# Opening of a cross-attention stage: own tokens picked by a product on TensorE, first self values moved, self maximum and sum moved

## The chip, the cores and the metric

The kernel runs on the 8 cores of one Trainium2 chip. Each core has TensorE (matrix products and transposes into PSUM; PE in the rows, PEld for its weight loads), VectorE (DVE), ScalarE (ACT), GpSimd (POOL) and SyncE (SP, which issues the DMAs here). The engines run their own instruction lists in order and meet through semaphores. The metric is device microseconds (us) of the slowest of the 8 cores. No core talks to another; each reads its inputs from HBM.

## The reference

Four batches of 256 tokens of width 256 pass through one decoder layer: a gated linear attention, then a block with self- and cross-attention over 1601 context rows, then a quantised feed-forward, each followed by a residual and a layer norm. The middle block, cut to what matters here:

```python
ln_out = _ln(hidden_states, ln_w, ln_b)
q = _ln(_fp8_linear(ln_out, wq, ...)); k = _ln(_fp8_linear(ln_out, wk, ...)); v = _fp8_linear(ln_out, wv, ...)
core = _gqa(q, k, v)                       # self-attention, 8 groups of 2 heads
qx = _ln(_fp8_linear(ln_out, wqx, ...))
kx, vx = split(cond @ w_kv_x.T); kx = _ln(kx)
xout = _gqa(qx, kx, vx)                    # cross-attention, 1601 context rows
out = _fp8_linear(concat(core, xout), wproj, ...)
x = _layernorm(x + out)
```

## The kernel before

Two cores share a batch: both compute all 256 tokens of the first attention (stage one), and from stage two on each computes its own 128 tokens (one of the two token tiles) as queries, with keys and values of all 256. Which tile is the core's own comes as data, `own` (a column of ones and one of zeros), since the program is the same on all cores.

Stage two, `attention_two`, begins at about 128.5 us. Its order of work is written out by hand for each engine, and PSUM places by hand too: `big` uses rotate over three slots of two banks, `small` ones share slot 4, the outputs of the cross-attention have slot 3. A use of a slot waits until the one before it there is released.

In the opening TensorE projects the context in units of four row tiles, `x_projected(f, m)` for group f and unit m (the last unit has 65 rows), three products for each because the operands are split in a high and a low part. ScalarE drains each unit (`x_drained`: square, copy, copy), VectorE sums the squares (`x_stats`, L1152; behind every second unit the scaling L1146), GpSimd takes the roots (`x_roots`). Beside that, VectorE normalises the rows of all tokens (`layernorm_rows`, L125, two operations) into `xn`, picks the own tokens out of the two tiles (`own_tokens`, L1268 and L1270: tile 0 times own[0], plus tile 1 times own[1]), and TensorE turns two tiles and the own one by six transposes (`rows_turned`, L1388). ScalarE scales and rounds them (`inputs_rounded`, first L972), which needs the small constants, VectorE finishes the rounding, and TensorE projects queries and keys (`inputs(0)`, L142).

The small constants come by seven DMAs from SyncE at the stage's start (L844, L846), and behind them SyncE issues the weights of the next group (L688) and the output weights (L858). Before the change the own tile has a semaphore of its own; the other six share one.

The middle: behind the turned queries and keys (`qk_turned`, `qk_split`) TensorE projects the first self values (`first_values`) and the last two units of group 1; ScalarE copies the values (L986) and makes the high part of the next weights (`high_group`, L717), GpSimd their low part (`low_group`, L723, one operation of 3.5 us). VectorE takes the values' low part, picks the own tokens of the residual (`own_tokens` again, L1268), sums two units' squares, and enters the loop over 8 groups. There group g takes the self maximum (L1221), the maxima of the cross scores (L1230), the reciprocal of the self sum (`self_sum`, L1225), on which GpSimd weights the self probabilities (L922) for TensorE's transposes (L1476); then `row_sums`, the next group's statistics (`inputs_stats`, L1199 first). At g = 0 TensorE has nothing else between the cross scores and these transposes.

Of the kernel before, what the change touches and what calls it, by code (L numbers as in the profile page):

```python
# [61 lines left out]
class Slots:  # L62
# [12 lines left out]
    def at(self, *use):  # L75
        return self.psum[self.place[use][0]]
# [51 lines left out]
def rows_normed(which):  # L128
    return sum(LN_TILES[:which + 1])
# [596 lines left out]
def attention_two(nc, sem, x_res, x_own, c, w_q, wmean, had, wb, const, nm, dram):  # L726
# [5 lines left out]
    with ExitStack() as ctx:  # L732
# [31 lines left out]
        xn = start[:, 0:3 * D].rearrange("p (t d) -> p t d", t=TT + 1)  # L764
        hT = start[:, 3 * D:6 * D].rearrange("p (k n) -> p k n", k=KD)
        picked, xn_part = start[:, 6 * D:7 * D], start[:, 7 * D:8 * D]
# [4 lines left out]
        names = ("consts_in own_in wp_in wp_hi_done wp_split memsets consts_ready pad_set qk_copied v_hi_done qk_stat qk_eps "  # L771
# [3 lines left out]
                 "ff_done had_in had_copied first_qk")  # L775
# [13 lines left out]
        small("X", 0, 3), small("V", 0), small("X", 1, 3)  # L789
# [52 lines left out]
        @block.sync  # L842
        def _(sp):
            sp.dma_start(own[:], dram["own_tile"]).then_inc(s["own_in"], 16)  # L844
            for n, dst in (("ln_w", lnw), ("ln_b", lnb), ("in_scales", inv), ("ln_params", ln), ("smooth", inv_smooth), ("proj_scales", pscale)):
                sp.dma_start(dst[:], dram[n]).then_inc(s["consts_in"], 16)  # L846
            for g in range(GROUPS):
                if g + 2 < GROUPS:
                    load_group(sp, wb, dram, g + 2)
                elif g == GROUPS - 2:  # L850

                    for part in PARTS:
                        sp.wait_ge(wb["split_" + part], GROUPS - 1)
                    sp.dma_start(had_in, dram["hadamard"]).then_inc(s["had_in"], 16)

                if g:
                    sp.wait_ge(s["wp_split"], g)
                sp.dma_start(wp_raw[:], dram["w_proj"][g]).then_inc(s["wp_in"], 16)  # L858

                if g < 2 * FF_WEIGHTS:  # L860
                    i = g
                    if i == 0:
                        sp.wait_ge(s["rounded"], 10)
                        sp.wait_ge(s["rounded_v"], 5)
                    elif i <= FF_WEIGHTS:
                        sp.wait_ge(s["ff_abs"], i)
                    else:
                        sp.wait_ge(s["ff_done"], i - FF_WEIGHTS)
                    sp.dma_start(ff_raw[:], dram[("w_gate", "w_up", "w_down")[i % 3]]).then_inc(s["ff_in"], 16)

        @block.gpsimd
        def _(pool):
# [37 lines left out]
            scale_group(pool, wb, 1)  # L910
# [3 lines left out]
            x_roots(0, 1)  # L914
            x_roots(1, 0)
# [37 lines left out]
        def _(act):  # L953
# [12 lines left out]
            def inputs_rounded():  # L966

                sl.wait_full(act, "HT")
                act.wait_ge(s["consts_ready"], 1)
                for n, (src, y, first) in enumerate(((slice(T, NX), y_own, 0), (slice(0, T), y_all, 2))):  # L970
                    for kd in range(KD):
                        last = act.activation(hT[:, kd, src], flat(at("HT"))[:, kd * NX + src.start:kd * NX + src.stop], ACT.Identity, bias=lnb[:, kd:kd + 1], scale=lnw[:, kd:kd + 1])  # L972
# [105 lines left out]
            qk_turned(0)  # L1078
            first_values_copied()
            high_group(act, wb, 1, "own")  # L1080
            x_drained(1, 2)
            x_drained(1, 3)
# [59 lines left out]
        def _(dve):  # L1142
# [123 lines left out]
            def own_tokens(n, tiles, part, out):  # L1266

                dve.tensor_scalar(part, tiles[:, 0], own[:, 0:1], 1.0, ALU.mult, ALU.mult).then_inc(s["part_ready"], 1)  # L1268
                dve.wait_ge(s["part_ready"], n + 1)
                dve.scalar_tensor_tensor(out=out, in0=tiles[:, 1], scalar=own[:, 1:2], in1=part, op0=ALU.mult, op1=ALU.add).then_inc(s["own_ready"], 1)  # L1270
# [17 lines left out]
            x_stats(0, 0)  # L1288
            layernorm_rows(dve, nm, LN_INNER, xn, x_res, mv, rstd)
            dve.wait_ge(nm["normed"], rows_normed(LN_INNER))  # L1290
            dve.wait_ge(s["own_in"], 16)
            own_tokens(0, xn, xn_part, xn[:, TT])
            dve.wait_ge(s["consts_in"], 16 * 6)
# [28 lines left out]
            first_values_low()  # L1322
            own_tokens(1, x_res, picked, x_own[:, 0])
            x_stats(1, 2)
            x_stats(1, 3)
            for g in range(GROUPS):
                f, more, project = g + 1, g + 1 < GROUPS, 0 < g < GROUPS - 1
                self_max(g)
                row_max(g, 0, 0)
                row_max(g, 0, 1)  # L1330
                row_max_joined(g, 0)
                self_sum(g)
# [10 lines left out]
                row_sums(g)  # L1343
                if more:
                    inputs_stats(f)
# [7 lines left out]
                if g:  # L1353
                    output_added(g - 1)
# [23 lines left out]
        def _(pe):  # L1378
# [3 lines left out]
            def rows_turned():  # L1382

                pe.wait_ge(s["own_ready"], 1)
                sl.wait_free(pe, "HT")
                for kd in range(KD):
                    for t in range(TT + 1):
                        m = pe.transpose(flat(at("HT"))[:, (kd * (TT + 1) + t) * P:(kd * (TT + 1) + t + 1) * P], xn[:, t, kd * P:(kd + 1) * P], ident[:])  # L1388
                sl.filled(m, "HT")
# [149 lines left out]
            first_values()  # L1539
            x_projected(1, 2)  # L1540
            x_projected(1, 3)
            pe.wait_ge(s["pad_set"], 1)
# [350 lines left out]
```

## Time and profile before

| | us |
|---|---|
| median of 3 runs (lowest, highest) | 443.81 (442.52, 446.92) |
| profiled execution, device time | 443.36 |
| its span on the slowest core, core 0 | 441.6 |
| stage one, stage two, feed-forward on core 0 | to about 128, to about 413, to the end |

Of core 0's span TensorE is busy 386.3 us (87%), VectorE 296.9 (67%), ScalarE 251.8 (57%), GpSimd 228.3 (52%).

A row of the timeline gives the start and the duration in us, the engine, the line of the kernel, the operation, out<-in by the program's names, the shapes and how many records stand in the row; in brackets is how long the engine was idle before it and what ended that. Times count from the first instruction of the span, on each core by itself. Buffers that share memory carry one name: `probs_cross` is also the rows `xn`, `ff_raw` also the rounding's scratch. A matrix product that the text calls a record is one pass; its end is modelled, and the next one starts before it. In the DMA rows the last number is the time from issue to landing.

### The profile page before, as it was taken

To read this page: it belongs to the slowest core of one execution; us is meant where nothing else is said; L and a number is where in the kernel's file an instruction comes from. 1 tells how busy PE (TensorE), PEld (TensorE's weight loads), DVE (VectorE), ACT (ScalarE), POOL (GpSimd) and SP (SyncE) were. 2 spreads that over 40 slices of the span, in tenths; PEclk is the share of its full clock that TensorE was granted. 3 is DMA by queue.
4 is the path that set the end of the run, shared out by engine and by line. 5 is a ranking of instruction groups with operands and counts; after the bars stand their busy time and mean duration, and the time that the engine had idled before them with its cause. 6 is when DMAs were issued, how large, how long until landed. Compare 5 with 4: busy or idle time off the path is not lost. (4 is left out here: it accounts for less than half of the span.)

```text
span 441.6 us, 6951 instructions; the slowest of 8 cores (436.4 to 441.6 us)
## 1 busy us (share of the span) xinstructions
PE 386.3 (87%) x2604; PEld 351.1 (80%) x2604; DVE 296.9 (67%) x610; ACT 251.8 (57%) x449; POOL 228.3 (52%) x225
## 2 busy tenths in 40 slices
PE   3998999997786988999999897999999999989482
PEld 3997888986776887889889797989889889878241
DVE  2366758697657977759769767469669666762553
ACT  3528173624318354778678576667868777674032
POOL 1526748274805446587647557437737633732130
PEclk9999999999879697799999998999999999999786
DMA  8822444210004032008008017001421301010000
GB/s 229 265 80 75 153 159 160 81 49 0 1 3 144 1 101 91 0 1 240 1 10 230 0 36 203 2 2 47 143 49 49 120 6 44 0 41 8 1 0 13
DMA packets 7377, 31.35 MB, mean 71 GB/s; under 512 B 2096, under 2 KB 2224, under 8 KB 5040
## 3 DMA queue, kind: packets, MB, share of 16 engines
q1 hardware_dynamic: 7344, 30.91, 22.7%
q8 instruction: 21, 0.34, 0.3%
q14 instruction: 12, 0.10, 0.1%
HBM read 30.77 MB, written 0.13 MB: 70 GB/s over the span
## 5 line engine op out<-in xcount | busy, mean ns | idle before, releaser
L135 PE MATMUL b_slot<-wb_hi,ctx_features_hi 128*128 128x256 f32 (+1 forms) x208 | 62.3, 300 | 1.4 <-PEq L152 1.0
L136 PE MATMUL b_slot<-wb_lo,ctx_features_hi 128*128 128x256 f32 (+1 forms) x208 | 59.9, 288 | 0.0
L137 PE MATMUL b_slot<-wb_hi,ctx_features_lo 128*128 128x256 f32 (+1 forms) x208 | 59.4, 285 | 0.0
L1513 PE MATMUL b_slot<-pT,vx 128*128 128x256 f32 (+1 forms) x208 | 50.7, 383 | 1.2 <-ACT rsum_rows L1066 1.0
L723 POOL TENSOR_TENSOR wb_lo<-wb_raw,wb_hi 128x1536 fp32r<-128x1536 f32 (+1 forms) x16 | 39.3, 2461 | 19.4 <-ACT wb_hi L717 17.3
L1513 PEld LDWEIGHTS b_slot<-pT,vx 128*128 128x128 f32 (+1 forms) x208 | 37.7, 190 | 6.3 <-issue 1.4
L135 PEld LDWEIGHTS b_slot<-wb_hi,ctx_features_hi 128*128 128x128 f32 (+1 forms) x208 | 39.9, 192 | 1.9 <-issue 1.2
L1023 ACT ACTIVATE probs_cross<-b_slot,mxx 128x1024 f32<-128x1024 f32 (+1 forms) x32 | 29.4, 926 | 19.7 <-DVE mxx L1234 19.7
L1230 DVE TENSOR_REDUCE mxp<-b_slot 128x1 f32<-128x1024 f32 (+1 forms) x32 | 30.8, 984 | 14.0 <-PE b_slot L137 14.0
L136 PEld LDWEIGHTS b_slot<-wb_lo,ctx_features_hi 128*128 128x128 f32 (+1 forms) x208 | 39.7, 191 | 0.5
L137 PEld LDWEIGHTS b_slot<-wb_hi,ctx_features_lo 128*128 128x128 f32 (+1 forms) x208 | 39.8, 191 | 0.0
L888 POOL TENSOR_TENSOR rx<-ssq,neg_half 128x8 f32<-128x8 f32 (+1 forms) x16 | 23.4, 1465 | 27.1 <-DVE ssq L1146 26.7
L962 ACT ACTIVATE kx_sq<-b_slot 128x512 f32<-128x512 f32 (+1 forms) x32 | 16.5, 517 | 35.4 <-PE b_slot L137 35.4
L1038 ACT ACTIVATE pT<-b_slot 128x1024 f32<-128x1024 f32 (+1 forms) x32 | 26.9, 865 | 10.6 <-PE b_slot L1497 10.5
L1160 DVE TENSOR_TENSOR kx_raw<-kx_raw,rx 128x1024 f32<-128x1024 f32 (+2 forms) x24 | 24.4, 1042 | 12.1 <-POOL rx L888 12.1
L135 PE MATMUL b_slot<-kx_hi,qk_hi 128*128 128x512 f32 x64 | 24.9, 389 | 3.9 <-DVE qk_lo L1217 3.8
L1497 PE MATMUL b_slot<-ident,probs_cross 128*128 128x128 f32 (+1 forms) x208 | 27.8, 281 | 0.0
L270 POOL TENSOR_TENSOR w_vg_lo<-vg_raw,w_vg_hi 128x2048 fp32r<-128x2048 f32 x4 | 18.2, 4540 | 17.3 <-ACT w_vg_hi L314 17.3
L696 POOL TENSOR_SCALAR wb_raw<-wb_raw,head_scale 128x256 f32<-128x256 f32 (+1 forms) x64 | 27.1, 443 | 0.0
L1497 PEld LDWEIGHTS b_slot<-ident,probs_cross 128*128 128x128 f32 (+1 forms) x208 | 24.9, 145 | 1.7
L1152 DVE TENSOR_REDUCE ssq<-kx_sq 128x4 f32<-128x512 f32 (+1 forms) x32 | 18.0, 577 | 11.2 <-ACT kx_sq L962 11.0
L920 POOL TENSOR_TENSOR wait_carrier<-sms 128x1 f32<-128x1 f32 x8 | 1.5, 193 | 46.3 <-DVE sms L1225 46.3
(318 smaller groups left out, 1233.9 us busy)
## 6 DMA issues: line engine op xcount, KB each, us to landing
wb_raw<-dram_w_group SPq DMA_DIRECT2D x8, 1024.0 KB, 9.4
vg_raw<-dram_abc_vg SPq DMA_DIRECT2D x4, 1024.0 KB, 5.6
wp_raw<-dram_w_proj SPq DMA_DIRECT2D x8, 512.0 KB, 3.6
sqk_raw<-dram_abc_sqk SPq DMA_DIRECT2D x3, 768.0 KB, 4.7
wo_raw<-dram_abc_wo SPq DMA_DIRECT2D x4, 512.0 KB, 3.3
ff_raw<-dram_w_gate SPq DMA_DIRECT2D x2, 1024.0 KB, 6.3
ff_raw<-dram_w_up SPq DMA_DIRECT2D x2, 1024.0 KB, 6.5
ff_raw<-dram_w_down SPq DMA_DIRECT2D x2, 1024.0 KB, 6.8
```

Source lines behind the costliest of these rows:

```text
L135: pe.matmul(out, lh, rh, start=first, stop=False, **kw)
L136: pe.matmul(out, lh, rl, start=False, stop=False, **kw)
L137: return pe.matmul(out, ll, rh, start=False, stop=last, **kw)
L696: last = pool.tensor_scalar(heads, heads, wb["head_scale"][:, kd, j:j + 1], 1.0, ALU.mult, ALU.mult)
L723: pool.tensor_tensor(wb["w"][1][:, :, heads], wb["raw"][g % 2][:, :, heads], wb["w"][0][:, :, heads].bitcast(F32), ALU.subtract).then_inc( ...
L888: pool.tensor_tensor(rx[:, t0:t1], ssq[:, t0:t1], neg_half[:, 0:t1 - t0], ALU.pow).then_inc(s["x_rms"], 1)
L1023: sl.release(act.activation(probs_x[:, n, k0:k1], flat(at("C", g, n, i))[:, 0:k1 - k0], ACT.Exp, bias=mxx[:, n:n + 1], accum_out=smp[:, n, ...
L1038: sl.release(act.activation(pT[m % 2][0:r, 0:n].rearrange("p t n -> p (t n)"), flat(at("T", g, m))[0:r, 0:n * 2 * P], ACT.Copy), "T", g, m)
L1160: last = dve.tensor_tensor(kx_raw[0:r, a:a + n], kx_raw[0:r, a:a + n], rx[0:r, a:a + n].unsqueeze(2).broadcast_to([r, n, P]), ALU.mult)
L1230: dve.tensor_reduce(mxp[:, n, i:i + 1], flat(at("C", g, n, i))[:, 0:k1 - k0], AX.X, ALU.max).then_inc(s["max_part"], 1)
L1497: last = pe.transpose(ps[0:r, (i * HPG + n) * P:(i * HPG + n + 1) * P], probs_x[:, n, t * P:t * P + r], ident[:])
L1513: last = pe.matmul(at("OX", g)[:, 0, 0:2 * P], vx[g % 2][0:r, t], pT[m % 2][0:r, i], start=t == 0, stop=t == CT - 1)
```

## The change

- The own tokens of the normalised rows are no longer picked on VectorE. VectorE multiplies the identity by the two columns of `own` (`own_selection`, two operations of 128x128), ahead of the normalised rows, and TensorE multiplies the rows by these two selections (four f32 products, own tokens turned and picked in one), then turns the two tiles by four transposes into another bank. ScalarE starts on the own tokens when the four products are done.
- The own tile's load counts on the semaphore of the other six, and the selection waits for all seven.
- The own tokens of the residual (`own_tokens`) are picked in group 0 behind `row_sums`, not ahead of the loop.
- `first_values` stands behind units 2 and 3 of group 1 on TensorE, its copy and the high part of the weights behind their drains on ScalarE, and it uses slot 3, that of the cross outputs, in place of slot 4.
- On VectorE the first values' low part and the sums of squares of units 2 and 3 stand behind the self maximum of group 0, and the self sum behind the first row maximum, not behind the first two and their join.
- GpSimd scales the weights of group 1 (`scale_group`, eight operations) behind its second roots, not ahead of the first.

```diff
@@ attention_two: places in the slots and in shared memory @@
-        xn = start[:, 0:3 * D].rearrange("p (t d) -> p t d", t=TT + 1)
+        xn = start[:, 0:TT * D].rearrange("p (t d) -> p t d", t=TT)
...
-        picked, xn_part = start[:, 6 * D:7 * D], start[:, 7 * D:8 * D]
+        select = start[:, 6 * D:7 * D].rearrange("p (t n) -> p t n", t=TT)
...
-        small("X", 0, 3), small("V", 0), small("X", 1, 3)
+        small("X", 0, 3), small("X", 1, 3)
+        order.append((("V", 0), 3))
@@ SyncE @@
-            sp.dma_start(own[:], dram["own_tile"]).then_inc(s["own_in"], 16)
-            for n, dst in (("ln_w", lnw), ("ln_b", lnb), ("in_scales", inv), ("ln_params", ln), ("smooth", inv_smooth), ("proj_scales", pscale)):
+            for n, dst in (("own_tile", own), ("ln_w", lnw), ("ln_b", lnb), ("in_scales", inv), ("ln_params", ln), ("smooth", inv_smooth), ("proj_scales", pscale)):
                 sp.dma_start(dst[:], dram[n]).then_inc(s["consts_in"], 16)
@@ GpSimd @@
             layernorm_root(pool, nm, LN_INNER, mv, rstd, const)
-            scale_group(pool, wb, 1)
             x_roots(0, 0)
             low_group(pool, wb, 1, "ctx")
             qk_roots(0)
             x_roots(0, 1)
+            scale_group(pool, wb, 1)
             x_roots(1, 0)
             low_group(pool, wb, 1, "own")
@@ ScalarE: inputs_rounded, and the order of the opening @@
-                sl.wait_full(act, "HT")
+                act.wait_ge(s["own_turned"], 1)
                 act.wait_ge(s["consts_ready"], 1)
                 for n, (src, y, first) in enumerate(((slice(T, NX), y_own, 0), (slice(0, T), y_all, 2))):
+                    if n:
+                        sl.wait_full(act, "HT")
+                    width = src.stop - src.start
                     for kd in range(KD):
-                        last = act.activation(hT[:, kd, src], flat(at("HT"))[:, kd * NX + src.start:kd * NX + src.stop], ACT.Identity, bias=lnb[:, kd:kd + 1], scale=lnw[:, kd:kd + 1])
+                        last = act.activation(hT[:, kd, src], flat(at("HT"))[:, 512 * n + kd * width:512 * n + (kd + 1) * width], ACT.Identity, bias=lnb[:, kd:kd + 1], scale=lnw[:, kd:kd + 1])
...
             qk_turned(0)
+            x_drained(1, 2)
+            x_drained(1, 3)
             first_values_copied()
             high_group(act, wb, 1, "own")
-            x_drained(1, 2)
-            x_drained(1, 3)
@@ VectorE @@
-            def own_tokens(n, tiles, part, out):
-
-                dve.tensor_scalar(part, tiles[:, 0], own[:, 0:1], 1.0, ALU.mult, ALU.mult).then_inc(s["part_ready"], 1)
-                dve.wait_ge(s["part_ready"], n + 1)
-                dve.scalar_tensor_tensor(out=out, in0=tiles[:, 1], scalar=own[:, 1:2], in1=part, op0=ALU.mult, op1=ALU.add).then_inc(s["own_ready"], 1)
+            def own_tokens():
+
+                dve.tensor_scalar(x_own[:, 0], x_res[:, 0], own[:, 0:1], 1.0, ALU.mult, ALU.mult).then_inc(s["part_ready"], 1)
+                dve.wait_ge(s["part_ready"], 1)
+                dve.scalar_tensor_tensor(out=x_own[:, 0], in0=x_res[:, 1], scalar=own[:, 1:2], in1=x_own[:, 0], op0=ALU.mult, op1=ALU.add).then_inc(s["own_ready"], 1)
+
+            def own_selection():
+
+                dve.wait_ge(s["consts_in"], 16 * 7)
+                for t in range(TT):
+                    last = dve.tensor_scalar(select[:, t], ident[:], own[:, t:t + 1], 1.0, ALU.mult, ALU.mult)
+                last.then_inc(s["own_ready"], 1)
...
             x_stats(0, 0)
+            own_selection()
             layernorm_rows(dve, nm, LN_INNER, xn, x_res, mv, rstd)
-            dve.wait_ge(nm["normed"], rows_normed(LN_INNER))
-            dve.wait_ge(s["own_in"], 16)
-            own_tokens(0, xn, xn_part, xn[:, TT])
-            dve.wait_ge(s["consts_in"], 16 * 6)
             dve.reciprocal(inv[:], inv[:])
...
             qk_split(0)
-            first_values_low()
-            own_tokens(1, x_res, picked, x_own[:, 0])
-            x_stats(1, 2)
-            x_stats(1, 3)
             for g in range(GROUPS):
                 f, more, project = g + 1, g + 1 < GROUPS, 0 < g < GROUPS - 1
                 self_max(g)
+                if g == 0:
+                    first_values_low()
+                    x_stats(1, 2)
+                    x_stats(1, 3)
                 row_max(g, 0, 0)
+                if g == 0:
+                    self_sum(g)
                 row_max(g, 0, 1)
                 row_max_joined(g, 0)
-                self_sum(g)
+                if g:
+                    self_sum(g)
...
                 row_sums(g)
+                if g == 0:
+                    own_tokens()
...
                 if g:
+                    if g == 1:
+                        dve.wait_ge(s["own_ready"], 2)
                     output_added(g - 1)
@@ TensorE @@
                 pe.wait_ge(s["own_ready"], 1)
+                pe.wait_ge(nm["normed"], rows_normed(LN_INNER))
                 sl.wait_free(pe, "HT")
+                ps = flat(at("HT"))
                 for kd in range(KD):
-                    for t in range(TT + 1):
-                        m = pe.transpose(flat(at("HT"))[:, (kd * (TT + 1) + t) * P:(kd * (TT + 1) + t + 1) * P], xn[:, t, kd * P:(kd + 1) * P], ident[:])
+                    for t in range(TT):
+                        m = pe.matmul(ps[:, kd * P:(kd + 1) * P], xn[:, t, kd * P:(kd + 1) * P], select[:, t], start=t == 0, stop=t == TT - 1)
+                m.then_inc(s["own_turned"], 1)
+                for kd in range(KD):
+                    for t in range(TT):
+                        m = pe.transpose(ps[:, 512 + (kd * TT + t) * P:512 + (kd * TT + t + 1) * P], xn[:, t, kd * P:(kd + 1) * P], ident[:])
                 sl.filled(m, "HT")
...
             qk_turned(0)
-            first_values()
             x_projected(1, 2)
             x_projected(1, 3)
+            first_values()
```

## Rows read from the trace of the kernel before

**Rows 1.** Spans and mean granted clock of the cores; the two slowest.

```profile
core 0: 441.6 us, clock 0.941
core 1: 441.4 us, clock 0.953
```

**Rows 2.** Timeline of core 0 in the opening: VectorE twice, TensorE, ScalarE (start, duration, both us).

```profile
132.61 0.68 DVE L1152 TENSOR_REDUCE ssq<-kx_sq 128x4 f32<-128x512 f32 x1
134.61 0.35 DVE L1268 TENSOR_SCALAR probs_cross<-probs_cross,own_tile 128x256 f32<-128x256 f32 x1
135.54 0.88 PE L1388 MATMUL b_slot<-ident,probs_cross 128*128 128x128 f32 x6 [0.96 <-DVE probs_cross L1270]
136.46 0.81 ACT L972 ACTIVATE probs_cross<-b_slot,lnb,lnw 128x128 f32<-128x128 f32 x2 [0.27 <-PE b_slot L1388]
```

**Rows 3.** The same timeline on core 1: SyncE, VectorE twice, ScalarE, TensorE.

```profile
132.83 0.44 SPq L846 DMA_DIRECT2D pscale<-dram_proj_scales  x1
132.86 0.68 DVE L1152 TENSOR_REDUCE ssq<-kx_sq 128x4 f32<-128x512 f32 x1
137.26 0.20 DVE L1294 RECIPROCAL inv_scales<-inv_scales 128x8 f32<-128x8 f32 x1 [1.52 <-DMA pscale<-dram_proj_scales]
138.06 0.81 ACT L972 ACTIVATE probs_cross<-b_slot,lnb,lnw 128x128 f32<-128x128 f32 x2 [1.63 <-DVE ln_params L1299]
142.83 0.36 PE L142 MATMUL b_slot<-wb_hi,xq_own 128*128 128x256 f32 x1 [2.61 <-DVE xq_own L677]
```

**Rows 4.** Last constant's issue on cores 0, 3, 2; its DMA row (us to landing) likewise.

```profile
131.41 0.43 SPq L846 DMA_DIRECT2D pscale<-dram_proj_scales  x1
130.58 0.43 SPq L846 DMA_DIRECT2D pscale<-dram_proj_scales  x1
132.40 0.43 SPq L846 DMA_DIRECT2D pscale<-dram_proj_scales  x1
pscale<-dram_proj_scales SPq DMA_DIRECT2D x1, 1.0 KB, 2.0
pscale<-dram_proj_scales SPq DMA_DIRECT2D x1, 1.0 KB, 1.8
pscale<-dram_proj_scales SPq DMA_DIRECT2D x1, 1.0 KB, 4.5
```

**Rows 5.** Timeline of core 0 in the middle: ScalarE, VectorE, GpSimd, VectorE, TensorE.

```profile
158.72 0.42 ACT L986 ACTIVATE v_self_hi<-b_slot 128x256 fp32r<-128x256 f32 x1
162.24 0.29 ACT L964 ACTIVATE vx<-b_slot 65x128 f32<-65x128 f32 x1
160.63 3.61 DVE L1268 TENSOR_SCALAR probs_cross<-x_res,own_tile 128x256 f32<-128x256 f32 x1
164.28 0.48 DVE L1270 SCALAR_TENSOR_TENSOR x_own<-x_res,own_tile,probs_cross 128x256 f32<-128x256 f32 x1
160.59 3.50 POOL L723 TENSOR_TENSOR wb_lo<-wb_raw,wb_hi 128x1536 fp32r<-128x1536 f32 x1 [1.25 <-ACT wb_hi L717]
168.25 0.16 DVE L1225 RECIPROCAL sms<-sms 128x2 f32<-128x2 f32 x1
169.72 0.63 PE L1476 MATMUL b_slot<-ident,probs_self 128*128 128x128 f32 x4 [2.19 <-POOL probs_self L922]
```

**Rows 6.** Timeline of core 0, later: VectorE's scaling of sums, GpSimd beside it.

```profile
210.53 1.07 DVE L1146 TENSOR_SCALAR ssq<-ssq 128x8 f32<-128x8 f32 x1
210.10 1.48 POOL L878 TENSOR_TENSOR qk_raw<-qk_raw,qk_mv 128x768 f32<-128x768 f32 x1
```

**Rows 7.** Timeline of core 0, stage one: TensorE, one f32 product.

```profile
91.13 0.39 PE L565 MATMUL a_slot<-v,AM 128*128 128x128 f32 x2
```

**Rows 8.** Timeline of core 1, VectorE; windows of core 0 (busy by engine, granted clock).

```profile
178.44 0.42 DVE L1199 TENSOR_TENSOR v_self_lo<-b_slot,v_self_hi 128x256 fp32r<-128x256 f32 x1 [0.18 <-ACT v_self_hi L995]
171.40:176.60 5.20, 5.20 (x26) 5.20 (x26) 3.21 (x8) 1.93 (x4) 4.06 (x9) 0.50 0.00 0
```

**Rows 9.** Page, costliest groups: VectorE's row maxima.

```profile
L1230 DVE TENSOR_REDUCE mxp<-b_slot 128x1 f32<-128x1024 f32 (+1 forms) x32 | 30.8, 984 | 14.0 <-PE b_slot L137 14.0
```

More of the change, by code:

```diff
@@ L769, in attention_two @@
         y_own, e_own = (views(ff_raw[:, c0:c0 + D].bitcast(BF16)) for c0 in (6 * D, 7 * D))
-        names = ("consts_in own_in wp_in wp_hi_done wp_split memsets consts_ready pad_set qk_copied v_hi_done qk_stat qk_eps "
+        names = ("consts_in wp_in wp_hi_done wp_split memsets consts_ready pad_set qk_copied v_hi_done qk_stat qk_eps "
                  "qk_rms qk_centred qk_normed qk_turned q_hi qk_lo x_squared x_copied x_summed x_eps x_rms x_normed kx_hi "
@@ L774, in attention_two @@
                  "rounded_s rounded_x rounded_v part_ready own_ready hT_ready y_ready rounded ff_in ff_abs ff_inv ff_wide "
-                 "ff_done had_in had_copied first_qk")
+                 "ff_done had_in had_copied first_qk own_turned")
         s = {n: sem("b_" + n) for n in names.split()}
```

## The prediction

> **What bounds the kernel now.** I read the spans of the cores first: the time is that of the slowest core, and cores 0 and 1 are nearly level at the top [rows 1]. The profiled execution took 443.36 us by its device time, 1.76 us more than the span of core 0; the median of the runs shown, 443.81, is 0.45 above it. I make the sum against 443.36. Then I read the timelines of the first 60 us of stage two, which begins at about 128.5 us, engine by engine, on core 0 and again on core 1, and last the DMA issues of the cores. The reader should see three things.
>
> First, in the opening on core 0 TensorE stands for the own tokens: its transposes wait 0.96 us for VectorE's L1270, and ScalarE, which has drained the second unit 0.27 us before, starts on them at 136.46 [rows 2].
>
> Second, on core 1 this is not what sets the time. VectorE picks the own tokens early and only then waits 1.52 us for the last small constant load; ScalarE starts at 138.06, and TensorE stands 2.61 us before the first projection [rows 3]. The load is in 4.4 us after its issue on core 1 (132.83 to 137.26) and 4.5 on core 2, against 2.0 on core 0 and 1.8 on core 3 [rows 3, 4]. In both pairs the late one is the core that came second: core 1's issue falls behind core 0's at 131.41, and core 2's at 132.40 behind core 3's at 130.58. Right behind these constants the first core of a pair issues its weights, 1.5 MB by their shapes.
>
> Third, in the middle VectorE's second picking of own tokens (L1268) takes 3.61 us where the same operation took 0.35 in the opening: it starts 0.04 us after GpSimd's 3.50 us low part of the weights (L723) and ends 0.15 us after it. Behind it stand the self maximum, the first row maxima and the self sum (L1225 at 168.25), and TensorE stands 2.19 us for the weighted probabilities [rows 2, 5]. A much smaller operation is held in the same way: one on 8 columns (L1146) takes 1.07 us and ends with GpSimd's subtraction [rows 6].
>
> **The change part by part.**
>
> *Selection on VectorE, at the head.* Two operations of 128x128 come in, ahead of the normalised rows, and wait for all seven constant loads; the two operations on 128x256 go. A selection costs between half of the 0.35 us of L1268 and all of it [rows 2]; I take 0.25, so 0.5 for both. The two rows are operations of L1268's kind and size: 0.7 us.
>
> *Picking on TensorE.* Four f32 products of 128x128 come in and two transposes go. The six transposes, one record each, take 0.88 us: 0.12 from one to the next and about 0.3 for the end of the last [rows 2]. A f32 product is two records [rows 7], so four are 8 steps of 0.12 and an end, 1.0 to 1.2; I take 1.1. Priced like transposes they would be 0.65.
>
> On core 0 the constants are in at 131.41 + 2.0 = 133.4 [rows 4] and VectorE is free at 132.61 + 0.68 = 133.3 [rows 2]: selection to 133.9, rows to 134.6, products to 135.8. ScalarE is free at 136.46 - 0.27 = 136.19 only. Gain 0.25 us and no more, since ScalarE's work on the second unit covers the rest; it would cover 0.4 us of late loads too.
>
> On core 1 VectorE is free at 132.86 + 0.68 = 133.5 and the loads are in at 137.26 [rows 3]. From there 0.5 + 0.7 + 0.1 (a semaphore) + 1.1 gives 139.66 for ScalarE's start, against 138.06: **1.6 us later**. Before, only small operations on the constants stood behind that wait; now the rows and TensorE's products do too. Lower end, with 0.36, 0.7, 0.1 and 0.65: 139.1, or 1.0 later. Upper end, with 0.7 for the selections and twice 0.7 and 1.1 for the rows and products: 141.7, or 3.6 later. Behind the products on TensorE's queue stand units 2 and 3 of the context, but the projection after them needs the rounded own tokens, which come 4.77 us after ScalarE's start (138.06 to 142.83); that path stays last.
>
> *Own tile's load on the common semaphore; GpSimd's scaling behind its second roots.* The loads are the same in the same order. The scaling leaves VectorE's rows alone and now runs beside VectorE's second half of the normalised keys. It is eight short operations, so each of VectorE's two can be held by one of them; nearest is L1146's 1.07 us beside a longer operation [rows 6]. I take nothing; the ends are -0.2 (what the rows gain) and 1.0.
>
> *First values behind the last two units.* Eight records of 128 columns, at 0.12 about 0.9 us, now stand behind the units instead of ahead. ScalarE drains the last unit until 162.24 + 0.29 = 162.53 [rows 5]; that frees the bank of the self scores, so they start 0.9 us earlier. But the copy of the values, at 158.72 now, moves behind that drain, to about 161.6, and ScalarE's high part and GpSimd's low part of the weights hang behind the copy: 1.87 us from the copy to the low part (158.72 to 160.59), then 3.50 [rows 5]. The low part moves to 163.5 to 167.0.
>
> *Self maximum and sum ahead, own tokens away from here.* The 3.61 + 0.48 us of VectorE go [rows 5]. Behind the self maximum, which needs the self scores only, now stand the low values, the last two sums of squares and their scaling L1146, this time on 5 columns. It falls inside the low part, as there is less than 3 us of work ahead of it on VectorE from 162.5 on. By [rows 6] I take it as held until 167.0. The first row maximum takes 0.98 us [rows 9], less a little overlap, and the self sum comes at 167.9, against 168.25 [rows 5]: **0.35 us earlier**. GpSimd is free for it at 167.0, so nothing more is lost there. If the 5 columns pass, the self sum is done before GpSimd is through, and TensorE's transposes start at 168.2 (1.2 behind the low part) instead of 169.72: 1.5 us earlier. No row shows 5 columns beside such a subtraction; 5 is nearer to the 8 that were held than to anything that passed, so I take the hold.
>
> The Trainium skill, Vector Engine (DVE) Microarchitecture Reference, section 5.1, lets an operation with one source in SBUF use both read ports for an odd run too, if source and destination sizes match, and GPSIMD Engine Reference, section Key points, has such operations contend with GpSimd. By that rule 5 columns are held as 8 are, and the sum below stands; were only even runs held, it would be 1.15 us lower.
>
> *Own tokens behind the cross sums.* 0.35 + 0.48 us of VectorE come in ahead of the statistics of the next group [rows 2, 5]. On core 1 VectorE stood only 0.18 us there: 0.65 counts. On core 0 TensorE ran at half clock then (0.50 from 171.4 to 176.6), and its projections set the time: nothing counts [rows 8].
>
> **Sum** for core 1: 441.4 + 1.6 - 0.35 + 0.65 = 443.3 us. Core 0: 441.6 - 0.25, and about 0 in the middle, 441.35. The slowest is then core 1; with the 1.76 outside the span **445.1 us**, 1.7 more than the profiled execution and 1.3 more than the median. About 1% (4.4 us) is what a measurement of this kernel can tell from no change; this is within it.
>
> **Rivals.**
>
> *The 5 columns are not held.* For it: so few columns. Against it: 8 were held for most of 1.07 us [rows 6]. Then the middle gives 1.5 - 0.65 = 0.85 us instead of costing 0.3: 445.1 - 1.15 = 443.9. Chance 0.15.
>
> *The constants are in time* (the other side). The late landings would be accidents of one execution, and the selection would wait for nothing that ScalarE does not cover. For it: two of the four cores shown land in 2 us. Against it: the late one is the second of its pair both times. Core 0 is then the slowest with 441.35: 443.1; with the first rival too about 442. It decides once the last constant is in 0.5 us or less after VectorE asks. Chance 0.15.
>
> The Trainium skill, HBM Reference, Specifications, has the two cores of a pair share the bandwidth of one memory domain. By it the second core's small loads run into its neighbour's weights in every execution, and this rival falls; the trace's two pairs agree.
>
> *TensorE's clock falls while it stands for the selection.* On core 1 it would stand some 3.6 us (VectorE's 3.7 us wait and its 1.2 of selection and rows, less the 1.3 by which TensorE's second unit outlasts VectorE on core 0, 135.54 - 0.96 - 133.29) [rows 2], longer than the 2.19 us after which core 0 went to half clock [rows 5, 8]. Its 30 records for units 2 and 3 would take up to twice as long, some 3.5 us more, and the products 1.1 more; of that the wait for the own tokens covers about 0.7. If half of the stretch is at half clock, 2 us: 447.1; with all of it 449. For it: the longer wait. Against it: the wait of 2.61 us that follows today shrinks, so a fall there may go. Chance 0.2.
>
> **How the numbers follow.** Forecast (late constants on the second cores, 5 columns held, clock as before) 0.5; not held 0.15; in time 0.15; clock 0.2. The likeliest gives 445.1. Downwards the range takes in the not-held and most of the in-time case, to 442.3; upwards the upper ends of the selection's price and of the scaling, and most of the clock case, to 448.0. Slower by over 1% (above 447.8) is about half of the clock case, 0.1; for faster by over 1% (below 438.9) I see no mechanism, 0.02; the rest, 0.88, lies within 1%.
>
> **What would show it.** On the second core of each pair: VectorE's selection behind 2 to 4 us of idle time ended by a constant's DMA, TensorE's first product behind it, and ScalarE's L972 one to two us later than now, counted from the start of the stage. In the middle: L1146 at 2 us or more, ending with GpSimd's L723, and the self sum right behind it and one row maximum. A short L1146, no idle time ahead of the selection, or half clock between 138 and 145 us would each prove a step wrong.

## The result, and the profile after

The changed kernel took 447.82 us (median), the kernel before 444.02 beside it: a ratio of 1.0070, 95% interval 1.0046 to 1.0094, or 3.1 us more. Some executions fall into a slower state, with a lower clock on one die: ratios and intervals leave them out and the medians do not, which is part of why the two medians lie 3.8 us apart. The forecast was 445.1 in a range of 442.3 to 448.0: the direction holds and so does the range, by 0.2 us, but the loss is about twice the 1.3 to 1.7 us that the sum gave. The profiled execution took 448.27 us.

Spans of the cores after (rows 1 has those of before):

```profile
core 1: 437.6 us, clock 0.964
core 2: 437.3 us, clock 0.964
...
core 5: 446.5 us, clock 0.938
...
core 7: 445.1 us, clock 0.942
```

The cores that come second in their pair, by the time at which they issue their last constant (0, 3, 5 and 7 in this execution), have spans of 442.3 to 446.5 us, the other four 437.3 to 440.9. The slowest, core 5, in the opening and in the middle (timeline: start, duration, engine, line; idle time and its releaser in brackets):

```profile
129.66 0.69 DVE L446 TENSOR_TENSOR x_res<-x_res,a_slot 128x512 f32<-128x512 f32 x1 [3.34 <-PE a_slot L137]
...
133.51 0.43 SPq L846 DMA_DIRECT2D pscale<-dram_proj_scales  x1
...
137.61 0.48 DVE L1279 TENSOR_SCALAR probs_cross<-ident,own_tile 128x128 f32<-128x128 f32 x2 [2.32 <-DMA pscale<-dram_proj_scales]
138.01 0.73 DVE L125 TENSOR_SCALAR probs_cross<-x_res,mvB,rstdB 128x256 f32<-128x256 f32 x2
...
138.89 2.05 PE L1404 MATMUL b_slot<-probs_cross 128*128 128x128 f32 x8 [2.31 <-DVE probs_cross L125]
140.73 1.06 PE L1408 MATMUL b_slot<-ident,probs_cross 128*128 128x128 f32 x4
140.97 0.81 ACT L975 ACTIVATE probs_cross<-b_slot,lnb,lnw 128x128 f32<-128x128 f32 x2 [2.78 <-PE b_slot L1404]
...
145.75 0.36 PE L142 MATMUL b_slot<-wb_hi,xq_own 128*128 128x256 f32 x1 [0.18 <-DVE xq_own L677]
...
163.97 0.69 DVE L1220 TENSOR_TENSOR qk_lo<-q_full,qk_hi 128x512 fp32r<-128x512 f32 x1
...
167.67 3.54 POOL L723 TENSOR_TENSOR wb_lo<-wb_raw,wb_hi 128x1536 fp32r<-128x1536 f32 x1 [4.02 <-ACT wb_hi L717]
...
169.02 2.22 DVE L1149 TENSOR_SCALAR ssq<-ssq 128x5 f32<-128x5 f32 x1
...
172.28 0.15 DVE L1228 RECIPROCAL sms<-sms 128x2 f32<-128x2 f32 x1
...
173.75 1.09 PE L1496 MATMUL b_slot<-ident,probs_self 128*128 128x128 f32 x4 [2.82 <-POOL probs_self L922]
...
193.72 0.69 DVE L1220 TENSOR_TENSOR qk_lo<-q_full,qk_hi 128x512 fp32r<-128x512 f32 x1
```

Its windows (length; busy us of PE, PEld, DVE, ACT, POOL; granted clock; DMA):

```profile
138.80:142.20 3.40, 3.31 (x15) 3.34 (x16) 1.31 (x7) 1.20 (x4) 1.64 (x1) 0.50 0.60 241
...
172.90:186.60 13.70, 12.85 (x55) 12.25 (x56) 9.43 (x29) 7.21 (x15) 6.75 (x12) 0.50 0.17 69
```

The opening of core 1, first of its pair:

```profile
127.09 0.69 DVE L446 TENSOR_TENSOR x_res<-x_res,a_slot 128x512 f32<-128x512 f32 x1 [3.26 <-PE a_slot L137]
...
132.69 0.48 DVE L1279 TENSOR_SCALAR probs_cross<-ident,own_tile 128x128 f32<-128x128 f32 x2
133.09 0.73 DVE L125 TENSOR_SCALAR probs_cross<-x_res,mvB,rstdB 128x256 f32<-128x256 f32 x2
133.97 1.13 PE L1404 MATMUL b_slot<-probs_cross 128*128 128x128 f32 x8
...
135.50 0.82 ACT L975 ACTIVATE probs_cross<-b_slot,lnb,lnw 128x128 f32<-128x128 f32 x2
```

On core 5 the selection stands 2.32 us for the last constant. TensorE stands behind it, and its products then run at 0.50 of the clock, the 1.2 GHz level: 2.05 us for the eight records that take 1.13 on core 1. In the middle the scaling of five sums (L1149) takes 2.22 us and ends with GpSimd's low part, TensorE stands 2.82 us for the weighted probabilities, and a second stretch at 0.50 follows, 13.7 us long.

Two stretches make every core comparable with every other, since stage one ends at a different time on each. **A** runs from VectorE's sum of the residual (L446) to ScalarE's first scaled bias (L972 before, L975 here). **B** runs between VectorE's first two splits of the queries (L1217 before, L1220 here). Here A is 140.97 - 129.66 = 11.31 us on core 5 and 135.50 - 127.09 = 8.41 on core 1, and B is 193.72 - 163.97 = 29.75 on core 5. Between A's end and B's start lie 23.0 to 23.2 us on all cores, before and after.

The same marks before, A on core 2 (an ordinary second core, 137.76 - 128.68 = 9.08 us) and B on core 0, whose clock falls (188.59 - 159.69 = 28.90):

```profile
128.68 0.69 DVE L446 TENSOR_TENSOR x_res<-x_res,a_slot 128x512 f32<-128x512 f32 x1 [3.22 <-PE a_slot L137]
...
137.76 0.81 ACT L972 ACTIVATE probs_cross<-b_slot,lnb,lnw 128x128 f32<-128x128 f32 x2 [0.55 <-DVE ln_params L1299]
```

```profile
159.69 0.69 DVE L1217 TENSOR_TENSOR qk_lo<-q_full,qk_hi 128x512 fp32r<-128x512 f32 x1
...
188.59 0.69 DVE L1217 TENSOR_TENSOR qk_lo<-q_full,qk_hi 128x512 fp32r<-128x512 f32 x1
```

| | A, first core of a pair | A, second core | B, clock full | B, cores where it falls |
|---|---|---|---|---|
| before | 8.8 | 8.86, 9.08, 9.15, 10.15 | 27.10 | up to 28.90 |
| after | 8.4 | 10.66, 11.26, 11.28, 11.31 | 27.05 | up to 29.75 |

So an ordinary second core loses 9.1 to 11.3, 2.2 us, in the opening. A core whose clock falls for long behind the weighted probabilities loses another 0.85 (28.90 to 29.75). Together that is 3.05, near the 3.1 us of the result. This adds up rows of different cores in two executions and proves nothing by itself; which edit costs what is for the experiments.

### The profile page after: what moved, and what is told of

Its sections match the earlier page's. It is cut to its first block and busy times, and to the rows that moved or that the text cites. A ratio compares the mean times of both kernels' runs of the same rounds, so it can differ in the third digit from the quotient of the medians.

```text
span 446.5 us, 6964 instructions; the slowest of 8 cores (437.3 to 446.5 us)
## 1 busy us (share of the span) xinstructions
PE 388.1 (87%) x2610; PEld 352.9 (79%) x2610; DVE 294.9 (66%) x610; ACT 252.0 (56%) x449; POOL 228.5 (51%) x225
## 5 line engine op out<-in xcount | busy, mean ns | idle before, releaser
L723 POOL TENSOR_TENSOR wb_lo<-wb_raw,wb_hi 128x1536 fp32r<-128x1536 f32 (+1 forms) x16 | 39.3, 2461 | 23.7 <-ACT wb_hi L717 21.6
L888 POOL TENSOR_TENSOR rx<-ssq,neg_half 128x8 f32<-128x8 f32 (+1 forms) x16 | 22.4, 1402 | 27.6 <-DVE ssq L1149 27.1
L696 POOL TENSOR_SCALAR wb_raw<-wb_raw,head_scale 128x256 f32<-128x256 f32 (+1 forms) x64 | 28.3, 464 | 0.0
L1517 PEld LDWEIGHTS b_slot<-ident,probs_cross 128*128 128x128 f32 (+1 forms) x208 | 25.1, 146 | 2.1 <-issue 0.4
L1014 ACT ACTIVATE kx_hi<-b_slot 128x1024 fp32r<-128x1024 f32 (+1 forms) x16 | 13.4, 839 | 19.3 <-PE b_slot L1469 19.3
```

The source lines that it names most:

```text
L696: last = pool.tensor_scalar(heads, heads, wb["head_scale"][:, kd, j:j + 1], 1.0, ALU.mult, ALU.mult)
L723: pool.tensor_tensor(wb["w"][1][:, :, heads], wb["raw"][g % 2][:, :, heads], wb["w"][0][:, :, heads].bitcast(F32), ALU.subtract).then_inc( ...
L888: pool.tensor_tensor(rx[:, t0:t1], ssq[:, t0:t1], neg_half[:, 0:t1 - t0], ALU.pow).then_inc(s["x_rms"], 1)
L1517: last = pe.transpose(ps[0:r, (i * HPG + n) * P:(i * HPG + n + 1) * P], probs_x[:, n, t * P:t * P + r], ident[:])
```

## The experiments

Each result is the ratio to runs of the kernel before taken beside it, with its 95% interval, and the median time. The experiments ran on three chips, so ratios are compared, not times.

**The wait by itself, taken away (e1) and put into the kernel before (e2).**

```diff
 # e1: changed kernel
-"own_tile" counted on consts_in with the six others
+sp.dma_start(own[:], dram["own_tile"]).then_inc(s["own_ready"], 16)
-    dve.wait_ge(s["consts_in"], 16 * 7)      # in own_selection
+    dve.wait_ge(s["own_ready"], 16)
+dve.wait_ge(s["consts_in"], 16 * 6)          # ahead of the reciprocals
 # e2: kernel before
+dve.wait_ge(s["own_in"], 16)
+dve.wait_ge(s["consts_in"], 16 * 6)
 layernorm_rows(dve, nm, LN_INNER, xn, x_res, mv, rstd)
...
-dve.wait_ge(s["own_in"], 16)
 own_tokens(0, xn, xn_part, xn[:, TT])
-dve.wait_ge(s["consts_in"], 16 * 6)
```

> The changed kernel, but the picking matrices wait for the own tile alone (its load comes first and counts by itself), and the six other constants are waited for ahead of the reciprocals, as in the kernel before. Theory W (the wait for all seven constants, on the later core of each pair, is the price): on the four later cores the first scaled bias of ScalarE starts some 2 us earlier than in the changed kernel (140.3, 139.9, 141.0, 139.6 us after the span's start there), the early cores don't move, TensorE no longer stands long enough ahead of the products to fall to half clock, and the time goes from 447.8 to about 445.3 (444.6 to 446.0). Rival M (the price lies in the new order of the middle): 447.3 to 448.0, whatever the opening does. Rival P (the products and their clock): the constants come in time, but the products still take 2 us each and the time is 447 to 448.

> The kernel before, with one edit: VectorE waits for the own tile and the six other constants ahead of the normalised rows instead of behind them. Theory W: this one wait reproduces most of the loss without any product or new order: the later core of each pair stands about 2 us ahead of the rows, the transposes begin that much later, and the time is 445.3 to 446.5 (1.3 to 2.5 us over the kernel before). Rivals M and P: the wait only moves from one side of the rows to the other, and the time stays within 0.5 us of the kernel before.

e1: 1.0004 (0.9985 to 1.0023), 444.31 us. e2: 1.0069 (1.0054 to 1.0084), 447.38 us. Timeline of e1, core 5:

```profile
135.70 0.47 DVE L1280 TENSOR_SCALAR probs_cross<-ident,own_tile 128x128 f32<-128x128 f32 x2
...
136.97 1.13 PE L1406 MATMUL b_slot<-probs_cross 128*128 128x128 f32 x8
...
138.56 0.82 ACT L976 ACTIVATE probs_cross<-b_slot,lnb,lnw 128x128 f32<-128x128 f32 x2
```

and of e2, core 2, a second core:

```profile
136.35 1.20 DVE L125 TENSOR_SCALAR probs_cross<-x_res,mvB,rstdB 128x256 f32<-128x256 f32 x2 [1.70 <-DMA pscale<-dram_proj_scales]
...
138.51 1.54 PE L1388 MATMUL b_slot<-ident,probs_cross 128*128 128x128 f32 x6 [2.59 <-DVE probs_cross L1270]
...
140.09 0.81 ACT L972 ACTIVATE probs_cross<-b_slot,lnb,lnw 128x128 f32<-128x128 f32 x2 [2.56 <-PE b_slot L1388]
```

Without the wait A falls to 8.4 to 9.2 us on all cores and the whole loss is gone, with every other edit still in, though core 2 of e1 again has a long fall of the clock (B of 29.78). On core 5 A falls from 11.31 to 8.40, by 2.9 us. The wait alone, in the kernel before, brings all of the loss: A is 11.1 on cores 2 and 4, and TensorE's six transposes take 1.54 us instead of 0.88 [rows 2], behind a stand of 2.59. On its two other second cores the stand is 1.40 and 1.41 us, the transposes take 0.88 and A is 9.24. Theory W holds; e1 lies 0.3 us below what it expected, e2 0.9 above.

**The two halves of the change apart (e3, e4).** e3 is the changed kernel with the middle of before (the edits of `V`, `first_values`, `self_sum`, `own_tokens` and `scale_group` taken back); e4 is the kernel before with those edits alone.

> The changed opening alone (selection, products, the wait for all constants); the middle is that of the kernel before: first values copied and subtracted in their old place, own tokens of the residual there, self sum behind the joined maximum, the scaling of the group ahead of the first roots. Theory W: +2.3 to +3.2 us over the kernel before, thus 446.3 to 447.3. Rival M: 0 to +1 us.

> The changed middle alone, on the opening of the kernel before: first values last in the bank, self maximum and sum ahead, own tokens of the residual behind the row sums, scaling of the group behind the roots of the second half. Theory W: 0 to +0.6 us over the kernel before (the self sum gives back 0.25, the own tokens ahead of the statistics cost up to 0.65 where nothing else holds the next group). Rival M: +2 us or more.

e3: 1.0037 (1.0014 to 1.0060), 445.94 us. e4: 0.9996 (0.9983 to 1.0008), 444.24 us. The new order of the middle costs nothing by itself and rival M falls. The opening alone, in the middle of its interval, gives about half of the loss only, 0.4 us under the least that was expected. Its second cores show the same A (10.96 to 12.40), but none of them a long fall of the clock in B (27.10 to 27.23). Whether that is what is missing is not shown: e2 has the whole loss, and its two late cores have no long fall in B either (27.1); there core 4, the slowest, lost 2.7 us by a fall between A and B (25.78 us instead of 23.0). Where the later falls strike differs from core to core, and the intervals of e3 and of the changed kernel overlap.

**The clock under the products (e5).**

```diff
 # rows_turned, changed kernel; the wait for the free slot moves ahead of the loop
+for n in range(20):
+    pe.transpose(ps[:, 512 + (n % 4) * P:512 + (n % 4 + 1) * P], ident[:], ident[:])
 pe.wait_ge(s["own_ready"], 1)
```

> The changed kernel with twenty extra transposes of the unit matrix on TensorE, at 0.12 us each about 2.4 us, into the part of the bank that the row transposes overwrite afterwards; TensorE does them while it would stand for the picking matrices. Theory C (part of the loss is TensorE's clock, which falls because it stands 2.3 us for the selection): on the later cores the eight records of the products take about 1.1 us instead of 2.05, the stretch from the residual's sum (L446) to the first scaled bias shrinks from 11.3 to about 10.3 us, and the time goes from 447.8 to 446 to 447. Rival (the late constants alone): products and stretch stay, and the time stays within 0.4 us of the changed kernel's 447.8. On the early cores the transposes delay the products by up to 1.3 us, which doesn't set the time.

1.0029 (1.0012 to 1.0047), 445.94 us. Core 2, a second core:

```profile
134.59 2.34 PE L1401 MATMUL b_slot<-ident 128*128 128x128 f32 x20
135.97 0.48 DVE L1279 TENSOR_SCALAR probs_cross<-ident,own_tile 128x128 f32<-128x128 f32 x2 [2.50 <-DMA pscale<-dram_proj_scales]
...
137.24 1.13 PE L1406 MATMUL b_slot<-probs_cross 128*128 128x128 f32 x8 [0.31 <-DVE probs_cross L125]
```

The selection still waits 2.50 us, yet the products take 1.13, and A is 10.0 to 10.6 on all cores. Work without use made the kernel some 1.8 us faster than the changed one by the two ratios (1.0029 and 1.0070): the late constants and the clock are two prices of one wait. How they share it is not settled. The intervals (to 1.0047, and from 1.0046) leave 1.8 us wide open; in the rows the products are 0.92 us shorter (2.05 to 1.13) of the 2.9 that the wait costs in A, while the transposes themselves hold A at 10.0 on the first cores.

**The hold in the middle (e6), and the two effects crossed (e11).**

```diff
 # e6 on e1, e11 on the changed kernel
-x_stats(1, 3)
+x_stats(1, 3, False)              # the sums, without L1149
 row_max(g, 0, 0)
 if g == 0:
     self_sum(g)
+    x_variance(1, 1)              # L1149
```

> The changed kernel with the own tile counted alone (as in e1_own_alone) and one edit more: the scaling of the last five sums of squares on VectorE (the operation that ends with GpSimd's low part of the weights) moves behind the self sum. Theory H (it is held by GpSimd, and holds up the first row maximum and the self sum): from the split of the queries to the self sum the changed kernel takes 8.31 us; without the hold 7.2 to 7.4, GpSimd's scaling of the probabilities starts right behind the low part, and the stretch between the first two splits goes from 27.05 to about 26.2 us, where the clock doesn't fall; the time goes 0.5 to 1 us below that of e1_own_alone (444.3), to about 443.5. Rival (the operation is late for reasons of its own, such as its input): the self sum stays at 8.3 and the time at 444.3.

> The changed kernel, wait for all seven constants and all, with one edit: the scaling of the last five sums behind the self sum. Theory: the two effects add; the later cores still need 11.3 us to the first scaled bias, the stretch between the splits is 25.85 us on all cores, with no long fall of the clock behind it, and the time is about 444.5 to 445. Rival (the late opening brings the fall back at another place): 446 or more. If the time comes out at 442, the late constants are not what cost the changed kernel its 3 us.

e6: 0.9936 (0.9916 to 0.9956), 441.52 us; e11: 1.0007 (0.9985 to 1.0030), 444.06 us. Timeline of e6, core 5:

```profile
161.24 0.69 DVE L1221 TENSOR_TENSOR qk_lo<-q_full,qk_hi 128x512 fp32r<-128x512 f32 x1
...
164.92 3.55 POOL L723 TENSOR_TENSOR wb_lo<-wb_raw,wb_hi 128x1536 fp32r<-128x1536 f32 x1 [4.00 <-ACT wb_hi L717]
...
166.16 1.21 DVE L1234 TENSOR_REDUCE mxp<-b_slot 128x1 f32<-128x1024 f32 x1
167.29 0.15 DVE L1229 RECIPROCAL sms<-sms 128x2 f32<-128x2 f32 x1
167.37 1.13 DVE L1150 TENSOR_SCALAR ssq<-ssq 128x5 f32<-128x5 f32 x1
...
169.67 0.63 PE L1499 MATMUL b_slot<-ident,probs_self 128*128 128x128 f32 x4 [1.46 <-POOL probs_self L923]
...
187.09 0.69 DVE L1221 TENSOR_TENSOR qk_lo<-q_full,qk_hi 128x512 fp32r<-128x512 f32 x1
```

The row maximum and the self sum pass beside the low part, while the scaling, now behind them, is held again to its end (168.50 and 168.47). The self sum comes 6.05 us after the split instead of 8.31 (7.2 to 7.4 were expected), TensorE stands 1.46 us instead of 2.82, and B is 187.09 - 161.24 = 25.85. The ratios, crossed:

| | selection waits for the own tile | for all seven |
|---|---|---|
| scaling ahead of the self sum | 1.0004 (e1) | 1.0070 (the change) |
| scaling behind it | 0.9936 (e6) | 1.0007 (e11) |

The wait costs 0.66 and 0.71%, the hold 0.68 and 0.63%: the two add, within the 0.2% or so of each interval. One is what the change brought in, 3.1 us; with that mended and the scaling moved, the rest of the change is 2.8 us faster than the kernel before. I had expected 0.5 to 1 us from the hold. In e11 the four late cores did not come down to the expected 25.85 in B: they stand at 26.5 to 26.6, with a short fall of the clock some 19 us behind the split, the other four at 25.8 to 25.9. A is 11.2 to 11.5 on three of the late cores, as expected, and 9.66 on core 7.

**Three smaller edits on top (e7, e8, e10), and the opening of before under the new middle (e9).** e7 moves `own_tokens()` from behind the row sums to just ahead of the first `output_added`. e8 has e6's and e7's edits and counts the weights, biases and input scales apart, so that ScalarE waits for these three only. e10 is e8 without e7's edit, and with L1149 behind the first joined row maximum. e9 is e4 with e6's edit.

> The changed kernel with the own tile counted alone (as in e1_own_alone) and one edit more: the own tokens of the residual move from behind the first row sums to just ahead of their first use, one group later. Theory: the two operations cost the next group 0.5 to 0.65 us; from the first reciprocal of the row sums to the second split it takes 11.33 us where the clock doesn't fall, and without them 10.75; the time goes to about 443.8. Rival (the wait behind them swallows them): the stretch and the time don't move.

> Everything that the theories ask for together: the own tile counted alone; the weights and biases of the norm and the input scales counted apart, so that ScalarE waits for these three and the last three constants are waited for behind the second sum of squares; the scaling of the last five sums behind the self sum; the own tokens of the residual one group later. Expected where the theories hold: 8.4 us from the residual's sum to the first scaled bias on all cores (before: 8.8, on the later cores 9.1 to 10.1), 7.3 us to the self sum, 25.7 us between the splits, thus 442 us (441 to 443) against 444.0 of the kernel before. If the middle's gains end in a later wait: 443.5 to 444.

> As e8_combined, but with the own tokens of the residual back behind the row sums, and the scaling of the last five sums behind the first joined row maximum instead of behind the self sum. In e6_variance it still took 1.13 us behind the self sum, ending with GpSimd's low part. Theory H: out of GpSimd's shadow it takes some 0.1 us, the first joined maximum and ScalarE's first cross exponentials come 1.0 us earlier, the stretch between the splits goes from 25.85 to between 25.0 and 25.6 us, and the time to about 441 (440.3 to 441.7). Rival (the second scores or GpSimd end last by then): 25.85 and 441.5, no change beside e6_variance.

> The opening of the kernel before (VectorE picks the own tokens, no selection, no product) with the changed middle and the scaling of the last five sums behind the self sum. Theory: the picking by TensorE gains nothing that counts, since ScalarE's work on the second unit covers it; 8.46 us from the residual's sum to the first scaled bias on the early cores (8.40 with the picking), up to 9.2 on the later ones, and 441.5 to 442.3 us, the same as e6_variance (441.5). Rival (the picking carries part of the gain): 443 us or more.

e7: 1.0006 (0.9972 to 1.0040). B is 26.45 and 26.47 on the two cores where the clock stays full, 0.6 less, as expected; the next group gives back 0.2 to 0.3 (32.5 us between row sums instead of 32.3). The time shows nothing, in an interval that a gain of 0.6 us would fit into.
e8: 0.9946 (0.9921 to 0.9971), 441.81 us. A is 8.41 on every core and B 25.27 on six of eight; the time is e6's.
e9: 0.9967 (0.9945 to 0.9989), 442.42 us. A is 8.46 on seven of the eight cores. Its interval overlaps e6's, so what TensorE's picking is worth isn't settled; in A it is 0.06 us.
e10: 0.9951 (0.9925 to 0.9976), 442.23 us. Timeline and window of core 4:

```profile
166.91 0.29 DVE L1153 TENSOR_SCALAR ssq<-ssq 128x5 f32<-128x5 f32 x1
...
168.38 0.63 PE L1504 MATMUL b_slot<-ident,probs_self 128*128 128x128 f32 x4 [1.46 <-POOL probs_self L925]
...
178.55 1.09 PE L1525 MATMUL b_slot<-ident,probs_cross 128*128 128x128 f32 x8 [1.95 <-DVE kx_lo L1173]
```

```profile
179.70:183.10 3.40, 3.40 (x10) 2.58 (x10) 3.26 (x6) 1.01 (x1) 3.01 (x4) 0.53 0.02 5
```

The scaling is nearly out of the shadow: it still ends with the low part but takes 0.29 us, and the row sums come 0.75 us earlier than in e6. But on seven of eight cores the clock falls behind the 1.95 us stand at 178.55, and B is 25.9 there, as in e6; on core 5, where it doesn't fall, 25.1. The mechanism held, and its gain was given back on TensorE's clock; the time is above the 440.3 to 441.7 expected.

## Why the prediction was right in direction and short in size

**Late constants on the second cores: right.** On cores 0, 3, 5 and 7 the selection stood 1.97 to 2.32 us for the last constant, on the others 0.24 at most; it landed 3.8 to 4.1 us after its issue there, 1.9 to 2.1 on the first cores. The rival that the constants come in time falls, and e2 shows that this wait alone makes the loss. All the traces together, 52 pairs, say when, if the spans of two neighbours start together: where the second core issued the load 0.7 to 2.5 us behind its neighbour, it landed 3.7 to 4.6 us later in 34 of 37 pairs; where both issued within 0.2 us, 2.3 to 3.3 us later on both; and 2.6 us or more behind, 2.4 to 3.5. The Trainium skill, HBM Reference, Specifications, has a pair's two cores share one domain's bandwidth; the four pairs fit that, though no run shows that it is the bandwidth that delays so small a load.

**Selection and rows: right. Products: right at full clock, wrong where it counted.** Selection 0.48 (0.5), rows 0.73 (0.7), products 1.13 (1.1). On the second cores the products took 1.75 to 2.05. That is the step that failed: the sum priced "1.1 for the products" at full clock on a core on which TensorE had just stood 2.3 us. The rival that named this had a chance of 0.2 and the time of 447.1 for half of its stretch, nearer to the 447.8 than my forecast, but in part by luck: of its terms only the products' 1.1 shows (0.92 measured), while the records of units 2 and 3 cost nothing that counts, as the 23.0 us between A and B show. What spoke against it (the later wait of 2.61 us shrinks) came true, to 0.18 at L142; but the fall came ahead of that, in the products themselves, and e5 shows that it cost time. It is the sign that the prediction named, half clock between 138 and 145 us. Half clock in the opening is not new in itself: core 1 had it before from 143.97 to 150.80, behind the projection that had waited. New is that it strikes the products that ScalarE waits for.

**The core that the loss was counted from: wrong.** The 1.6 us were taken against core 1 (A of 10.15), where the issue of one load, the input scales, took 1.65 us. The other second cores stood at 8.86 to 9.15, where the late opening costs 2.2. The sum's own A, 10.15 + 1.6 = 11.75, is even above the 11.31 measured: VectorE has the last constant 7.95 us behind the residual's sum on core 5 (137.61 - 129.66), 1.4 earlier than the sum had it (137.26 - 127.91), and that more than hid the 0.95 that the products took longer (2.05 against 1.1). Two errors thus offset each other in the sum's opening, by luck; of the 2.2 us the products at half clock are 0.92. The range held because it took in most of the clock rival.

**Core 0's gain in the opening: right,** 0.4 on the first cores (8.8 to 8.4) against 0.25, and hidden.

**The middle.** The hold of five columns was right (2.22, ending with the low part), and so was the size of its rival: 1.15 forecast for "not held", 1.20 in B (27.05 to 25.85). The self sum came 0.25 earlier (8.56 to 8.31 behind the split) against 0.35. Not foreseen: the stretch from there to the reciprocal of the row sums is 0.39 shorter (7.79 to 7.40). The own tokens cost 0.57 (10.76 to 11.33 from there to the next split) against 0.65. The moved scaling cost nothing, as taken. At full clock the middle is thus level (27.10 to 27.05). "Nothing counts" on cores at half clock is not borne out: 28.90 became 29.75, though on other cores and with a longer fall, so what part the own tokens have in it is not shown.

**Still open:** why the clock falls long on one core and not on another with the same rows. Only its average over cores can be told, below.

## What to carry to other kernels

A wait on a common count is a wait for its slowest load: work moved behind it should wait for its own load alone, above all on the core that issues its loads second in a pair. Where such a wait makes TensorE stand, price the products behind it at the lower clock too. And look at which tiny VectorE operation runs into a long GpSimd one right ahead of the critical sum; moving one operation of five columns by two places was worth 2.8 to 3.0 us, more than anything that the change meant to gain, and gave the lowest time here (e6, 441.5 us; e8, e9 and e10, which have the scaling moved too, can't be told from it by their intervals).

## What the runs showed of the hardware

**VectorE beside GpSimd.** Beside the same subtraction (L723) the scaling of 128x5 was held 2.22, 1.13 and, reached late, 0.29 us, each time to that instruction's end, while in the kernel before, where it comes behind that instruction, it takes 0.17; row maxima, and a reciprocal of 128x2 (0.15), were not. The Trainium skill, SBUF — State Buffer, section "SBUF: two separate sides", calls the shared ports an exclusive lock for the whole instruction, and Vector Engine (DVE) Microarchitecture Reference, section 5.1, lists copy, cast and tensor_scalar among the operations that use both ports, an odd count too where source and destination match in size; the rows agree.

**TensorE's clock and how long it stood.** In the opening, over the changed kernel, e2, e3 and e11, it stood 1.96 to 3.49 us ahead of the products (in e2 the transposes) on 13 cores, and on all 13 they ran slow: products of 1.75 to 2.05 us instead of 1.13, transposes of 1.54 instead of 0.88. On four cores it stood 1.40 to 1.57 us, and they took 1.13 and 0.88.

The falls in the middle are less regular. Cores with a fall to half clock that begins 5 to 24 us behind the first split and lasts more than 6 us, by the stand ahead of the weighted probabilities: 14 of 40 where that is 2.8 us (the change, e1, e4, e5, e7), 5 of 24 where it is 2.2 (before, e2, e3), 1 of 40 where it is 1.46 (e6, e8 to e11). Shorter falls in the same place are common in all three (31 of 40, 14 of 24 and 18 of 40 with them). This may be why the hold was worth 2.8 us where B at full clock shows 1.2: the slowest core sets the time, and in the traces of five of the eight kernels with a stand of 2.2 or 2.8 us it is one with such a long fall. No run takes the two apart.
